# Second layer of a 4096-node graph network: last block of 512 rows aggregated in two halves of columns, own features ahead of each block's last chunk

### What does this kernel compute?

```python
# x: 4096 x 256 float32; adj: 4096 x 4096 int32, few ones
x = layernorm(x + gat(x, adj, W))          # first layer: masked softmax attention
# second layer
mask = (adj > 0)
deg = mask.sum(1)
agg = mask @ x / max(deg, 1)
self_f = x @ W_self + b_self
nb_f = agg @ W_nb + b_nb
out = relu(concat([self_f, nb_f]) @ W_comb + b_comb)
return layernorm(x + out)
```

### What does the change do?

There are two parts. In blocks 1 to 6 TensorE computes the own features ahead of the aggregation's last chunk and no longer behind it, and VectorE adds the bias ahead of the copy of the aggregate. In block 0 the own features stay behind the last chunk, and VectorE now does the bias of block 0 directly behind its copy of the aggregate, ahead of the masks of block 1. In the last block the aggregation goes in two halves of 256 columns each: each half has its 4 chunks of 8 masks, all over 256 columns, its own copy of the aggregate, its neighbour features (two tiles of 128 rows), its layer norm and its store. The masks of a half still go through 8 buffers: each waits for the use of the mask 8 before it. The own features of the last block come ahead of the last chunk of the first half.

```diff
@@ -353,10 +353,10 @@
                     traffic(s, c)
-            def store(s):
-                sp.wait_ge(ln_done, NS + s + 1)
-                sp.dma_start(out[ds(s * SW, SW), :].rearrange("(t p) d -> p t d", p=P),
-                             result).then_inc(stored, 16)
+            def store(s, t0=0, t1=SUB):
+                sp.wait_ge(ln_done, NS + s + (2 if t0 else 1))
+                sp.dma_start(out[s * SW + t0 * P:s * SW + t1 * P, :].rearrange("(t p) d -> p t d", p=P),
+                             result[:, t0:t1, :]).then_inc(stored, 16)
             def transpose_x1(s):
@@ -373,8 +373,11 @@
             for s in range(NS):
                 if s + 2 < NS:
                     transpose_x1(s + 2)
-                store(s)
-            sp.wait_ge(stored, 16 * NS)
+                if s < NS - 1:
+                    store(s)
+            store(NS - 1, 0, SUB // 2)
+            store(NS - 1, SUB // 2, SUB)
+            sp.wait_ge(stored, 16 * (NS + 1))
         @block.gpsimd
@@ -409,7 +412,7 @@
             nc.gpsimd.tensor_tensor(out=mscale[:, 1:2], in0=mscale[:, 1:2], in1=minus_half[:, 0:1],
                                     op=ALU.pow).then_inc(mpow_done, 1)
-            with pool.Fori(0, 2 * NS) as at:
+            with pool.Fori(0, 2 * NS + 1) as at:
                 pool.wait_ge(var_done, at + 1)
                 nc.gpsimd.tensor_tensor(out=rstd[:], in0=rstd[:], in1=minus_half[:], op=ALU.pow).then_inc(
                     rstd_done, 1)
@@ -620,29 +623,51 @@
                     last = times_m(ps[:, 4 + t, 0:D], x1T[s % 2], t, 0)
                 last.then_inc(own_done, 1)
-            def neighbour_features(s):
-                pe.wait_ge(agg_copied, s + 1)
+            def neighbour_features(s, t0=0, t1=SUB):
+                pe.wait_ge(agg_copied, s + (2 if t0 else 1))
                 pe.wait_ge(feat_b, s + 1)
-                for t in range(SUB):
+                for t in range(t0, t1):
                     times_m(ps[:, 4 + t, D:2 * D], aggT, t, 1).then_inc(feat_done, 1)
-            def finish_tile(s):
-                aggregate(s, NC - 1)
-                own_features(s)
+            def aggregate_half(half, c):
+                lo, hi = half * SW // 2, (half + 1) * SW // 2
+                for b in range(BITS):
+                    pe.wait_ge(mask_ready, BITS * NC * (NS - 1) + BITS * (NC * half + c) + b + 1)
+                    for k in range(KD):
+                        for h in range(2):
+                            at = (LOW if h else 0) + k * P
+                            last = nc.tensor.matmul(ps[:, k, lo:hi], x1s[:, NC * b + c, at:at + P],
+                                                    mask16[:, b, lo:hi], start=c == 0 and b == 0 and h == 0,
+                                                    stop=c == NC - 1 and b == BITS - 1 and h == 1,
+                                                    skip_group_check=True)
+                    last.then_inc(mask_used, 1)
             aggregate_first()
-            finish_tile(0)
-            for s in range(1, NS):
+            aggregate(0, NC - 1)
+            own_features(0)
+            for s in range(1, NS - 1):
                 pe.wait_ge(agg_copied, s)
                 aggregate(s, 0)
                 neighbour_features(s - 1)
                 for c in range(1, NC - 1):
                     aggregate(s, c)
-                finish_tile(s)
-            neighbour_features(NS - 1)
+                own_features(s)
+                aggregate(s, NC - 1)
+            pe.wait_ge(agg_copied, NS - 1)
+            aggregate_half(0, 0)
+            neighbour_features(NS - 2)
+            for c in range(1, NC - 1):
+                aggregate_half(0, c)
+            own_features(NS - 1)
+            aggregate_half(0, NC - 1)
+            aggregate_half(1, 0)
+            neighbour_features(NS - 1, 0, SUB // 2)
+            for c in range(1, NC):
+                aggregate_half(1, c)
+            neighbour_features(NS - 1, SUB // 2, SUB)
         @block.scalar
@@ -785,14 +810,17 @@
                 last = nc.scalar.activation(Ms[:, i, 0, :, :], M[:, :, :], ACT.Copy, scale=mscale[:, 1:2])
             last.then_inc(m_hi, 1)
-            def keep_layer_operands(s):
-                act.wait_ge(mask_used, BITS * NC * (s + 1))
+            def keep_layer_operands(s, half=None):
+                lo, hi = (0, SW) if half is None else (half * SW // 2, (half + 1) * SW // 2)
+                act.wait_ge(mask_used, BITS * NC * (s + 1 + (half or 0)))
                 since(act, feat_done, SUB * s)
-                nc.scalar.mul(aggT[:, 0, 0, :], ps[:, 0, :], 1.0 / (MASK_ONE * X1_SCALE)).then_inc(agg_hi, 1)
-            for s in range(NS):
+                nc.scalar.mul(aggT[:, 0, 0, lo:hi], ps[:, 0, lo:hi], 1.0 / (MASK_ONE * X1_SCALE)).then_inc(agg_hi, 1)
+            for s in range(NS - 1):
                 keep_layer_operands(s)
+            keep_layer_operands(NS - 1, 0)
+            keep_layer_operands(NS - 1, 1)
         @block.vector
@@ -984,31 +1012,31 @@
                     nc.vector.scalar_tensor_tensor(mixed[:, t, :], out_ps[:, t, 0:D], rsum[:, t:t + 1], row,
                                                    ALU.mult, ALU.add).then_inc(attn_read, 1)
-            def moments_of(tiles, at):
+            def moments_of(tiles, at, t0=0, t1=SUB):
                 since(dve, ln_done, at)
-                for t in range(SUB):
+                for t in range(t0, t1):
                     last = nc.vector.bn_stats(stats[:, t, :], tiles(t))
...
-            def normalise(dst, tiles, at):
+            def normalise(dst, tiles, at, t0=0, t1=SUB):
                 dve.wait_ge(rstd_done, at + 1)
-                for t in range(SUB):
+                for t in range(t0, t1):
                     last = nc.vector.tensor_scalar(dst(t), tiles(t), mean[:, t:t + 1], rstd[:, t:t + 1],
                                                    ALU.subtract, ALU.mult)
                 last.then_inc(ln_done, 1)
@@ -1118,17 +1146,27 @@
             last.then_inc(m_split, 1)
             unpack_late(0, 3)
-            def keep_aggregate(s):
-                dve.wait_ge(mask_used, BITS * NC * (s + 1))
+            def unpack_half(half, c):
+                w = words[:, NS - 1, c % 2, half * SW // 2:(half + 1) * SW // 2]
+                for b in range(BITS):
+                    dve.wait_ge(mask_used, BITS * NC * (NS - 1) + BITS * (NC * half + c - 1) + b + 1)
+                    bit_of(mask[:, b, half * SW // 2:(half + 1) * SW // 2], w, c, b).then_inc(mask_ready, 1)
+            def keep_aggregate(s, half=None):
+                lo, hi = (0, SW) if half is None else (half * SW // 2, (half + 1) * SW // 2)
+                done = s + 1 + (half or 0)
+                dve.wait_ge(mask_used, BITS * NC * done)
                 since(dve, feat_done, SUB * s)
                 unscale = 1.0 / (MASK_ONE * X1_SCALE)
-                nc.vector.tensor_scalar(aggT[:, 0, 1, :], ps[:, 1, :], unscale, None, ALU.mult).then_inc(agg_hi1, 1)
-                dve.wait_ge(agg_hi, s + 1)
-                nc.vector.scalar_tensor_tensor(aggT[:, 1, 0, :], ps[:, 0, :], unscale, aggT[:, 0, 0, :],
+                nc.vector.tensor_scalar(aggT[:, 0, 1, lo:hi], ps[:, 1, lo:hi], unscale, None,
+                                        ALU.mult).then_inc(agg_hi1, 1)
+                dve.wait_ge(agg_hi, done)
+                nc.vector.scalar_tensor_tensor(aggT[:, 1, 0, lo:hi], ps[:, 0, lo:hi], unscale, aggT[:, 0, 0, lo:hi],
                                                ALU.mult, ALU.subtract)
-                dve.wait_ge(agg_hi1, s + 1)
-                nc.vector.scalar_tensor_tensor(aggT[:, 1, 1, :], ps[:, 1, :], unscale, aggT[:, 0, 1, :],
+                dve.wait_ge(agg_hi1, done)
+                nc.vector.scalar_tensor_tensor(aggT[:, 1, 1, lo:hi], ps[:, 1, lo:hi], unscale, aggT[:, 0, 1, lo:hi],
                                                ALU.mult, ALU.subtract).then_inc(agg_copied, 1)
             def bias_features(s):
@@ -1139,46 +1177,63 @@
                                                bias[:].rearrange("p (o d) -> p o d", o=1).broadcast_to([P, SUB, D]),
                                                ALU.mult, ALU.add).then_inc(feat_b, 1)
-            def sum_features(s):
+            def sum_features(s, t0=0, t1=SUB):
                 dve.wait_ge(feat_b, s + 1)
-                for t in range(SUB + 1):
-                    if t < SUB:
+                for t in range(t0, t1 + 1):
+                    if t < t1:
                         dve.wait_ge(feat_done, SUB * s + t + 1)
                         nc.vector.scalar_tensor_tensor(feat[:, t, :], ps[:, 4 + t, D:2 * D],
-                                                       rdeg[:, ds(SUB * s + t, 1)], feat[:, t, :],
+                                                       rdeg[:, SUB * s + t:SUB * s + t + 1], feat[:, t, :],
                                                        ALU.mult, ALU.add).then_inc(feat_sum, 1)
-                    if t > 0:
```

(52 more changed lines are left out.)

### Where does the old version spend its time?

One profiled execution on the slowest core, in us unless ns is written; L12 is line 12 of the kernel. 1 busy time (PEld: TensorE's weight loads), 2 busy tenths in 40 slices (PEclk: granted clock), 3 DMA queues, 4 the chain that ended last, 5 costly groups with the idle time before them and its releaser, 6 DMA issues.

```text
span 893.2 us, 14608 instructions
## 1 busy us (share of the span) xinstructions
PE 848.8 (95%) x5702; PEld 566.0 (63%) x5702; DVE 615.3 (69%) x1638; ACT 341.9 (38%) x400; POOL 29.0 (3%) x43
## 2 busy tenths in 40 slices
PE   6887999999999999989999999899999999999995
PEld 5774666666666767767777868687455455555553
DVE  2878867776697687777888788897465465464554
ACT  3998767556555546445454533121100000000000
POOL 1110000000000000000000000000000000000000
PEclk9999999999999999999999999999999999999998
DMA  7862999876788799989999999990211011011000
GB/s 261 265 208 86 277 336 298 237 211 186 212 210 230 189 232 244 234 225 230 258 256 270 240 237 205 175 186 4 39 34 45 27 25 48 24 34 38 24 25 23
DMA packets 229012, 147.10 MB, mean 165 GB/s; under 512 B 149712, under 2 KB 220752, under 8 KB 220752
## 3 DMA queue, kind: packets, MB, share of 16 engines
q1 hardware_dynamic: 226880, 144.74, 63.2%
q10 hardware_dynamic: 2064, 1.44, 0.5%
HBM read 76.94 MB, written 33.55 MB: 124 GB/s over the span
## 4 chain that ended last, share of the span: by engine, by line
issue 89%; DVE 4%; PE 3%; ACT 2%; DMA 1%; POOL 1%; SPq 0%; POOLq 0%; DVEq 0%; ACTq 0%
PE ps L450 1%; DVE values L912 1%; ACT square_junk L672 1%; ACT edges L690 1%; ACT similar L680 1%; DVE mask L832 1%; PE ps L439 1%; DMA Ph<-in_L_gnn_W_dram 1%; DVE exps_split L943 1%; DMA exps_split<-in_x_dram 0%; PE ps L497 0%; DVE mask L827 0%; DVE Ph L967 0%; DVE Pl L967 0%; PE ps L463 0%
## 5 line engine op out<-in xcount | busy, mean ns | idle before, releaser
L539 PE MATMUL ps<-values,Ph 128*128 128x257 f16 x1024 | 280.6, 274 | 10.9 <-DVE mixed L984 10.9
L541 PE MATMUL ps<-values,Ph 128*128 128x256 f16 x1024 | 281.4, 275 | 0.0
L543 PE MATMUL ps<-values,Pl 128*128 128x257 f16 x1024 | 279.8, 273 | 0.0
L584 PE MATMUL ps<-mask,values 128*128 128x512 f16 x1024 | 223.6, 379 | 0.4 <-DVE mask L861 0.4
L516 PE MATMUL ps<-similar 128*128 128x512 f16 x864 | 199.4, 379 | 6.5 <-DVE exps_split L943 4.5
L584 PEld LDWEIGHTS ps<-mask,values 128*128 128x128 f16 x1024 | 100.1, 98 | 118.2 <-DVE mask L861 0.9
L861 DVE TENSOR_SCALAR mask<-words 128x512 uint16<-128x512 uint16 x512 | 126.7, 288 | 53.7 <-PE ps L584 53.1
L727 ACT ACTIVATE ps<-ps,exp_bias 128x1024 f32<-128x1024 f32 (+1 forms) x80 | 80.2, 1002 | 198.8 <-PE ps L516 198.7
L943 DVE TENSOR_TENSOR exps_split<-ps,exps_split 128x1024 f16<-128x1024 f32 (+1 forms) x80 | 89.2, 1115 | 87.8 <-ACT exps_split L736 87.4
L516 PEld LDWEIGHTS ps<-similar 128*128 128x128 f16 x864 | 83.8, 98 | 93.6 <-DVE exps_split L943 6.2
L690 ACT ACTIVATE edges<-adj_in,minus_half 128x2048 uint8<-128x2048 int32 x64 | 128.6, 2009 | 25.0 <-DMA adj_in<-in_adj_dram 25.0
(11 more groups left out here) (106 smaller groups left out, 471.1 us busy)
## 6 DMA issues: line engine op xcount, KB each, us to landing
adj_in<-in_adj_dram SPq DMA_DIRECT2D x64, 1024.0 KB, 6.2
kept_exps<-exps_split SPq DMA_DIRECT2D x112, 256.0 KB, 3.1
X<-in_x_dram SPq DMA_DIRECT2D x4, 1024.0 KB, 9.0
out_dram<-similar SPq DMA_DIRECT2D x8, 512.0 KB, 2.9
exps_split<-in_x_dram SPq DMA_DIRECT2D x4, 512.0 KB, 4.5
mirror_in<-in_x_dram SPq DMA_DIRECT2D x4, 512.0 KB, 6.7
mirror_in<-kept_exps SPq DMA_TRANSPOSE x112, 4.3
similar<-values SPq DMA_TRANSPOSE x64, 2.4
```

The costliest lines, as they stand in the source:

```text
L539: nc.tensor.matmul(out_ps[:, t, 0:D + 1], hi, row[:, 0:D + 1], start=first and kk == 0, stop=False, skip_group_check=True)
L541: nc.tensor.matmul(out_ps[:, t, 0:D], hi, row[:, LOW:LOW + D], start=False, stop=False, skip_group_check=True)
L543: last = nc.tensor.matmul(out_ps[:, t, 0:D + 1], lo, row[:, 0:D + 1], start=False, stop=end and kk == 1, skip_group_check=True)
L584: last = nc.tensor.matmul(ps[:, k, :], x1s[:, ds(jb, 1), at:at + P].rearrange("p o n -> p (o n)"), mask16[:, b, :], start=first and b == 0 ...
```

### What were the times without the change?

| | before |
|---|---|
| median of 3 runs | 897.44 us (897.37 to 898.01) |
| the profiled execution | 895.18 us, span of its trace 893.2 us |
| PE busy | 848.8 us (95%) |
| DVE busy | 615.3 us (69%) |
| ACT busy | 341.9 us (38%) |
| DMA, mean | 165 GB/s |
| mean granted clock of TensorE | 0.993 |

### What did the forecast say?

TensorE was taken to set the pace in the second layer. The terms 13.3 + 1.7 + 4.2 + 1.4 + 1.0 - 5.7 = +15.9 us on 897.4 gave 913.3 us, range 909.5 to 917, with chance 0.95 of slower.

### What happened to the run time?

The kernel now needs 2.5% more time.

| | before | changed |
|---|---|---|
| median | 897.73 us (897.37 to 899.33, 4 runs) | 921.42 us (915.35 to 924.34, 4 runs) |
| the profiled execution | 895.18 us, span 893.2 us | 915.35 us, span 913.6 us |
| ratio to the kernel before | | 1.025, 95% interval 1.0221 to 1.028 |
| PE busy in the profile | 848.8 us | 856.5 us |
| mean granted clock of TensorE | 0.993 | 0.987 in the profile, 0.982, 0.982 and 0.983 in the others |

The changed kernel is 2.5% slower. Its profiled execution was the fastest of its four, and also the one with the highest clock.

What follows compares the result with a forecast made beforehand.

Steps and rivals of the forecast that it cites:

- a sum of waits at full clock: Second layer: each TensorE stall counted at its length, no term for a lower clock; sum +15.9 us.
- The waits at the boundaries: Six block boundaries: TensorE idles for the aggregate's copy and next mask, 2.2 us each, 13.3 us.
- Behind block 0: Boundary behind block 0: block 1's masks queue behind the bias, which needs the own features; about 1.7 us.
- Own features and the first half's neighbour features: Last block: these move from the tail to ahead of the aggregation's end, 2.8 and 1.4 us, 4.2 us.
- The wait between the halves: Last block: TensorE waits for a half-size copy and a mask, 1.4 us.
- The wait for masks: Last block: eight 256-column masks last TensorE 3.5 us while a layer norm holds VectorE 3.8 or more; 0.7 us added.
- Shorter matmuls: Last block: matmuls of 256 columns cost 0.3 us more.
- The tail: From the end of aggregation: 16.4 us falls to about 10.7 with half the rows and the bias done, 5.7 us less.
- The other side: Boundary waits hidden, only the last block counts: 897.4 + 4.2 - 5.7 = 895.9 us; chance of faster 0.03.

### Why the prediction failed although its waits were right

**Main cause.** The new order of own features made TensorE wait at each block boundary, 16.5 us in all, and behind many of those waits the clock that it was granted fell for a while to half, 1.2 GHz and not 2.4, which cost about 7 us more. With the old order in blocks 0 to 6 and the halves kept, the kernel took 897.21 us against 896.09 us for the kernel before (ratio 1.0004, 0.9974 to 1.0035); with the new order alone and no halves it took 920.14 us (ratio 1.0275). With the new order kept, but a second pair of PSUM banks and the masks unpacked ahead of the copy, it took 895.93 us (ratio 1.0003). So the order costs through the wait and what follows it, and the halves neither add to the loss nor make up for it.

**The step that failed: a sum of waits at full clock.** The prediction was 913.3 us, with a range of 909.5 to 917, and the median came at 921.42 us. It counted each stall as its length and gave the matmuls behind it no term: they were to run as before. They do not. Each block of the aggregation begins with a chunk of 32 matmuls right behind the wait. In the changed kernel's profile three of these first chunks ran long, two with 8.75 us for 7.07 and one with 5.32 for 3.66: 2 x 1.68 + 1.66 = 5.0 us. In another profile of the same program five did, 8.3 us. With matmuls on unused data put into the waits, the stalls stayed as long, no chunk was slow, and the kernel took 914.64 us beside 921.88 us on the same chip: 7.2 us for the clock, which the prediction had no term for.

The profile of before could not show this at a boundary, since TensorE never idled there. It did hold two waits of that length in the first layer, which the change leaves alone, and the matmuls behind both ran at full clock. In the changed kernel's profile the matmuls behind the same two waits ran slow, 7.04 us for 5.35 and 4.45 for 2.76. First the two rows of before, then those of the changed kernel:

```profile
72.31 5.35 PE L516 MATMUL ps<-similar 128*128 128x512 f16 x24 [2.04 <-ACT similar L680]
84.03 2.76 PE L516 MATMUL ps<-similar 128*128 128x512 f16 x12 [2.57 <-DVE exps_split L943]
```

```profile
73.46 7.04 PE L519 MATMUL ps<-similar 128*128 128x512 f16 x24 [2.04 <-ACT similar L705]
86.73 4.45 PE L519 MATMUL ps<-similar 128*128 128x512 f16 x12 [2.57 <-DVE exps_split L971]
```

So a single profile in which nothing runs slow behind such waits is no ground for a term of zero.

The Trainium skill tells of this in "TensorE: Matmul & The Clock Gate", section "HAM oscillation — how this bites in real kernels": matmul bursts with waits for data between them start again at the lower clock. The traces agree in part. Behind one wait of 2.30 us the mean granted clock of the next 8 us was 0.79, and the 32 matmuls took 8.75 us; behind another of the same length it was 1.00, and they took 7.07. Of the six waits of 2.24 to 2.30 us, three were followed by slow matmuls in one profile and five in another.

**The waits at the boundaries: right, a little small.** The forecast was that TensorE would have nothing to do while the aggregate is copied out and the next mask is made: 2.2 us at each of six boundaries, 13.3 us. Its own two times, 843.75 for the start of that gap and about 846.1 for its end, are 2.35 us apart, so the term was already a little small by its own rows. The time from one block's first chunk to the next's grew from 32.87 us (846.37 - 813.50 in the kernel before) to 35.33 us (720.33 - 685.00 in the changed one, where neither chunk is slow), so 2.46 us for each of five, and 2.39 us at the sixth: 14.7 us. The idle time in the rows, 2.30 us, is 0.16 us less, since the profile lists a chunk with 7.07 us where the next work can start 6.91 us after it (656.58 - 649.67). Behind block 0 the forecast was 1.7 us, and 1.8 us came.

**The last block, in halves: right within 0.6 us in each term.** Own features and the first half's neighbour features ahead of the aggregation's end were put at 4.2 us and took 3.9 (2.62 + 1.31). The wait between the halves was put at 1.4 us and took 1.56. The wait for masks while VectorE was held by a layer norm was put at 0.7 us and took 0.59. Shorter matmuls were put at 0.3 us, and that is what the 256 of them took more than 128 of 512 columns (27.97 against 27.63 us). The tail, from the last copy of the aggregate to the end, was put 5.7 us shorter and came 6.3 us shorter: most of the difference is the store of half a block, which from the last normalised tile to the end of the span took 913.6 - 911.0 = 2.6 us where 3.2 was counted.

**The sum in the second layer.** 14.7 + 1.8 + 1.6 + 0.6 + 3.9 + 0.3 - 6.3 = +16.6 us without the clock, where 15.9 was forecast. The kernel with matmuls put into its waits shows just that: 263.26 us from block 0's own features to the end, against 246.65 us before, +16.6 us. With the clock's 5.0 us the sum is 21.6, and the changed kernel's profile shows 268.38 - 246.65 = +21.7 us. For the median, 897.4 + 16.6 + 7.2 = 921.2 us, beside the 921.42 measured. That the profiled execution came so near the forecast was luck: its first layer happened to be 1.3 us faster (645.22 against 646.55), and only three chunks were slow, so it lay, at 915.35 us, inside the range; the other three did not (921.22 to 924.34 us).

**Why halving the last block brought nothing.** The tail's 6.3 us were paid for ahead of it: work of TensorE that had been in the tail beside the copy (3.9 us), the waits between and in the halves (2.2 us) and the shorter matmuls (0.3 us) come to 6.4 us. Measured: +0.15 us in the second layer with the halves alone.

**The other side** was that the boundary waits would be hidden and 895.9 us would come. Nothing hid them in the changed kernel. The kernel with two pairs of banks and earlier masks, where they are gone, took 895.93 us. That the two figures agree is in part chance: the 895.9 started from 897.4, where the kernel before took 896.09 us beside that run, and left out the wait for masks and the shorter matmuls of the last block (0.9 us here).

### What carries over to other kernels?

Before work of the bounding engine is moved away from a place, ask what it covers there: here 2.6 us of own features covered a copy of 1.9 us and a mask, and moving them laid bare 2.4 us at each boundary. To take the wait away, this kernel gave the next work somewhere to go (a second pair of banks) and made its inputs first (masks ahead of the copy); that both are needed is argued, not shown. And a stall of TensorE that repeats can cost more than its length: give the clock a term of its own, between none and all of the stalls, each with the slow stretch that follows (here 1.7 us), and let the range reach to it. Filling the wait with matmuls, at equal length, tells the two apart.

### What did the runs show of the hardware that was not expected?

The same waits of 2.30 us were followed by the lower clock in some cases and not in others. In one profile of the changed kernel the clock fell behind the waits ahead of blocks 4, 5 and 7, in another behind those ahead of blocks 2, 3, 4, 6 and 7. No drop stood behind the shorter waits (1.67, 1.40, 1.27 and 0.43 us in the rows) in either. The shortest wait of the second layer with slow matmuls behind it was 2.01 us, ahead of the neighbour features in the tail of the kernel with the new order and no halves. In the first layer, the same for every kernel here, a wait of 2.04 us was followed by slow matmuls in 4 of the 8 profiles, and one of 2.57 us in 5 of them. What decides it for one wait was not settled here; the mean granted clock of the changed kernel's runs lay between 0.979 and 0.987.

The first layer drifts by itself: in two profiles of the same program (the changed one with matmuls in its waits, profiled on two chips) block 0's own features began at 643.34 and at 651.49 us, 8.2 us apart (slow matmuls behind the two waits just named, in the second profile only, are 3.3 us of that; the rest was not traced), while the second layer's time agreed within 0.05 us. So a span is a poor measure of a change of 1 us in the last third of this kernel, and a stretch of the timeline a good one.
